# Router logits computed inside the layer norms, with the nodes as rows, in a two-block GNN and FFN kernel

### What does this kernel compute?

```
h = layernorm(x)                         # x is 6250 x 256
# first mixture, 8 experts, Wr is 256 x 8
rw = softmax(h @ Wr);  topw, topi = top_k(rw, 2);  topw = topw / sum(topw)
x = x + shared(h) + sum over the two chosen experts of topw * expert(h)
...
h = layernorm(x)
# second mixture, 4 experts, gW is 256 x 4
gates = softmax(h @ gW + gb);  topv, topi = top_k(gates, 2);  topw = softmax(topv)
x = x + shared_mlp(h) + sum over the two chosen experts of topw * expert_mlp(h)
```

### What does the change do?

`norm_stage` gets an argument `route`. Where it is given, PE's program is written out for all 49 tiles instead of looping. Behind the transposes of tile t come the products of tile t-1: `xT` of that tile is the stationary operand (two halves of 128x128) and the router's weights are the moving one (8 or 4 columns), so that the logits come out with the nodes on the partitions. Each tile has its own 8 or 4 columns of `pG`, one PSUM bank for all 49. The products of tile t-1 wait for ACT's copy of that tile to `xT`.

`router` loses its PE program, `lt`, `pL`, the loop over blocks and five of its eight semaphores. DVE fills `logits` from `pG` with one instruction over all tiles, a copy or, with a bias, an addition. For that `gb` is loaded as 128 equal rows. The load of `wr` moves ahead of norm 1. Norm and router share an outer stage that has no semaphores of its own.

```diff
-def norm_stage(nc, kit, c, a, X, add, outs, want):
+def norm_stage(nc, kit, c, a, X, add, outs, want, route=None):
...
+                    if route is not None:
+                        wr, logits = route
+                        for t in range(NT + 1):
+                            if t < NT:
+                                pe.wait_ge(normed, t + 1)
+                                pe.wait_ge(kept, t // UT * UT + ring2(t % UT))
+                                for h in range(2):
+                                    ins = nc.tensor.transpose(pT[t % UT % 2][:, h, :],
+                                                              xs[:, t % UT, h * P:(h + 1) * P], c.ident[:, :])
+                                ins.then_inc(turned, 1)
+                            if t:
+                                m = t - 1
+                                pe.wait_ge(kept, UT + m + 1)
+                                for h in range(2):
+                                    nc.tensor.matmul(logits[:, m, :], outs["sbuf"][:, h, m * P:(m + 1) * P], wr[:, h, :],
+                                                     start=(h == 0), stop=(h == 1))
+                        return
                     with pe.Fori(0, NB) as i:
...
-def router(nc, kit, c, xT, wr, E, gbias, at_f, w1, w2, gate):
+def router(nc, kit, c, pG, E, gbias, at_f, w1, w2, gate):
...
-                with pe.Fori(0, NB) as i:
-                    pe.wait_ge(kept, i + 1)
-                    for m in range(2):
-                        for k in range(2):
-                            ins = nc.tensor.matmul(pL[m][:, :], wr[:, k, :], xT[:, k, ds(i * UT * P + m * CH, CH)],
-                                                   start=(k == 0), stop=(k == 1))
-                    ins.then_inc(prod, 1)
...
-                    for k in range(UT):
-                        ins = nc.tensor.transpose(pG[:, k, :], lt[:, k * P:(k + 1) * P], c.ident[0:E, 0:E])
...
-                dve.wait_ge(put, NB + 1)
+                if gbias is None:
+                    ch.link(v.tensor_copy(logits[:, :, 0:E], pG[:, :, :]))
+                else:
+                    ch.link(v.tensor_tensor(logits[:, :, 0:E], pG[:, :, :], gbias[:, :, :].to_broadcast([P, NT, E]),
+                                            ALU.add))
...
-                    norm_stage(nc, kit, c, a, X, "input", {"sbuf": xT, "rows": slots_in, "rows_sb": rows}, "both")
                     loads(nc, kit, [(wr[:, :, :], a["L0_ffn_Wr"].rearrange("(k p) e -> p k e", p=P))])
-                    router(nc, kit, c, xT, wr, E0, None, pick, w1, w2, None)
+                    with kit.stage() as route:
+                        pG = route.ps("pG", [P, NT, E0])
+                        norm_stage(nc, kit, c, a, X, "input", {"sbuf": xT, "rows": slots_in, "rows_sb": rows}, "both",
+                                   (wr, pG))
+                        router(nc, kit, c, pG, E0, None, pick, w1, w2, None)
...
-                    (gb[:, :], a["L1_ffn_gb"])])
+                    (gb[:, 0, :], a["L1_ffn_gb"].rearrange("e o -> o e").to_broadcast([P, E1]))])
```

More of the change, by code:

```diff
@@ L1625, in _ @@
                                              accum_out=outs["sumsq"][:, m:m + 1]).then_inc(squared, 1)
-def router(nc, kit, c, xT, wr, E, gbias, at_f, w1, w2, gate):
+def router(nc, kit, c, pG, E, gbias, at_f, w1, w2, gate):
     with kit.stage() as st:
         sb, ps, sem = st.sb, st.ps, st.sem
-        lt = sb("lt", [E, UT * P])
         logits = sb("logits", [P, NT, 8])
@@ L1644, in router @@
         hit = sb("hit", [P, NT, 8])
[L1645 to L1648, removed]
+        own, asked, given = sem("own"), sem("asked"), sem("given")
         with nc.Block() as block:
-            @block.tensor
-            def _(pe):
-                with pe.Fori(0, NB) as i:
-                    pe.wait_ge(kept, i + 1)
-                    for m in range(2):
-                        for k in range(2):
-                            ins = nc.tensor.matmul(pL[m][:, :], wr[:, k, :], xT[:, k, ds(i * UT * P + m * CH, CH)],
-                                                   start=(k == 0), stop=(k == 1))
-                    ins.then_inc(prod, 1)
-                    pe.wait_ge(kept, i + 2)
-                    pe.wait_ge(put, i + 1)
-                    pe.sem_inc(passed, 1)
-                    for k in range(UT):
-                        ins = nc.tensor.transpose(pG[:, k, :], lt[:, k * P:(k + 1) * P], c.ident[0:E, 0:E])
-                    ins.then_inc(turned, 1)
             @block.vector
@@ L2327, in program @@
             gate = rest.sb("gate", [P, NT, E1])
-            gw, gb = rest.sb("gw", [P, 2, E1]), rest.sb("gb", [E1, 1])
+            gw, gb = rest.sb("gw", [P, 2, E1]), rest.sb("gb", [P, 1, E1])
             with kit.stage() as st:
@@ L2363, in program @@
                 inverse_norms(nc, kit, sumsq)
[L2364 to L2367, removed]
+                with kit.stage() as route:
+                    pG = route.ps("pG", [P, NT, E1])
+                    norm_stage(nc, kit, c, a, X, "scaled", {"sbuf": xT, "adds": rows, "scale": sumsq}, "turned",
+                               (gw, pG))
+                    router(nc, kit, c, pG, E1, gb, route.sb("pick", [P, NT, 2]), route.sb("w1", [P, NT, 1]),
+                           route.sb("w2", [P, NT, 1]), gate)
             experts_relu(nc, kit, c, a, xT, gate, X, out)
```

### What did one profiled run look like?

One profiled execution on the slowest core, in us unless ns is written; L12 is line 12 of the kernel. 1 busy time (PEld: TensorE's weight loads), 2 busy tenths in 40 slices (PEclk: granted clock), 3 DMA queues, 4 the chain that ended last, 5 costly groups with the idle time before them and its releaser, 6 DMA issues. The chain is left out here.

```text
span 6823.0 us, 88590 instructions
## 1 busy us (share of the span) xinstructions
PE 4355.4 (64%) x17087; PEld 3163.3 (46%) x17088; DVE 3327.4 (49%) x7830; ACT 827.8 (12%) x2019; POOL 3535.6 (52%) x3600
## 2 busy tenths in 40 slices
PE   1456566645566763556663399999980556667679
PEld 0334444433344442334442188888870344445435
DVE  6366666655666674656667411011016344444645
ACT  0200000020000011000000133222220000001312
POOL 3577777477777747777771150000016777774000
PEclk6777778777778887777876699999995777789789
DMA  5433333343333334333332331111115333333011
GB/s 184 130 105 104 105 105 105 97 116 104 104 105 104 105 99 115 104 104 104 104 105 69 101 108 34 63 60 47 63 51 160 103 103 103 103 102 101 1 46 43
DMA packets 335554, 642.46 MB, mean 94 GB/s; under 512 B 72564, under 2 KB 215792, under 8 KB 333680
## 3 DMA queue, kind: packets, MB, share of 16 engines
q0 software_dynamic: 175472, 478.82, 25.2%
q1 hardware_dynamic: 150464, 155.39, 7.3%
q10 hardware_dynamic: 9552, 7.61, 0.4%
HBM read 544.09 MB, written 97.86 MB: 94 GB/s over the span
## 5 line engine op out<-in xcount | busy, mean ns | idle before, releaser
L941 POOL DMA_INDIRECT rows<-table,ix x2352 | 2304.4, 980 | 741.2 <-issue 684.8
L1201 PE MATMUL acc<-rows,hot 128*128 x5856 | 1628.1, 436 | 228.0 <-DVE hot L1048 175.9
L1201 PEld LDWEIGHTS acc<-rows,hot 128*128 128x128 f32 x5856 | 1168.2, 212 | 644.1 <-issue 433.4
L1048 DVE TENSOR_TENSOR hot<-iota,drel 128x256 f32<-128x256 f32 x1464 | 617.7, 428 | 571.3 <-PE acc L1201 566.9
L1246 POOL DMA_INDIRECT rows<-emb,ix x784 | 760.4, 970 | 261.0 <-issue 229.4
L1367 PE MATMUL acc<-rows,hot 128*128 x1952 | 581.4, 460 | 340.1 <-DVE hot L1288 323.8
L1042 DVE TENSOR_TENSOR rows<-rows,pw 128x1024 f32<-128x1024 f32 x588 | 712.5, 1212 | 0.0
L1367 PEld LDWEIGHTS acc<-rows,hot 128*128 128x128 f32 x1952 | 429.3, 232 | 475.5 <-issue 401.6
L1939 PE MATMUL p<-w,xT 128*128 128x256 f32 x2496 | 558.5, 382 | 22.0 <-ACT xT L1959 22.0
L1930 PE MATMUL p<-xt,w 128*128 128x256 f32 x2496 | 553.5, 380 | 9.7 <-DMA b<-in_b2all 9.7
L1939 PEld LDWEIGHTS p<-w,xT 128*128 128x128 f32 x2496 | 469.0, 190 | 97.8 <-issue 36.8
(11 more groups left out here) (394 smaller groups left out, 4252.9 us busy)
## 6 DMA issues: line engine op xcount, KB each, us to landing
rows<-table,ix POOLq DMA_INDIRECT x2352, 2.8
xg<-slots_in SPq DMA_DIRECT2D x79, 256.0 KB, 2.8
slots_out<-ys SPq DMA_DIRECT2D x78, 256.0 KB
table<-hs SPq DMA_DIRECT2D x147, 130.0 KB, 2.1
own_row<-table SPq DMA_DIRECT2D x21, 896.0 KB, 11.4
slots_in<-zsp SPq DMA_DIRECT2D x9, 1664.0 KB, 23.0
xin<-in_x POOLq DMA_DIRECT2D x14, 896.0 KB, 5.6
rows<-emb,ix POOLq DMA_INDIRECT x784, 2.7
```

The source lines that it names most:

```text
L941: pool.indirect_dma_start(rows[:, h * GB + k, 0:RW], None, table, bass.IndirectOffsetOnAxis(ap=ix[:, h, k:k + 1], axis=0)).then_inc(landed ...
L1048: v.tensor_tensor(hot[j][:, :, :], c.iota[:, 0:P].rearrange("p (o n) -> p o n", o=1).to_broadcast([P, 2, P]), c.drel[:, ds(q * W + j * 2, ...
L1201: ins = nc.tensor.matmul(A, hot[j][:, k, :], four[:, j * 2 + k, :], start=False, stop=False, skip_group_check=True)
```

### How long did it take before?

| | us |
|---|---|
| median of three runs | 6826.47 (6823.01 to 6829.37) |
| the profiled execution | 6824.6 |
| its span, first to last instruction | 6823.0 |
| norm 1, from its first DVE instruction to its last ACT copy | 3744.8 to 3832.2 |
| router 1, to the last copy of logits | 3839.4 to 3879.1 |
| norm 2 | 6388.2 to 6463.1 |
| router 2, to the last copy of logits | 6464.6 to 6515.1 |

### What happened to the run time?

Faster: a run takes 1.2% less time than it did.

| | before | changed |
|---|---|---|
| median | 6827.92 us (6823.01 to 6830.76, 4 runs) | 6747.69 us (6745.20 to 6750.74, 4 runs) |
| the profiled execution | 6824.6 us, span 6823.0 | 6749.8 us, span 6748.1 |

The ratio is 0.9883, with a 95% interval from 0.9866 to 0.9901. The changed kernel is 80.2 us faster. The forecast was 81.0 us.

A forecast was written before the change was run, and what follows sets the result against it. Stages do not overlap, the routers being PE-DVE chains, the norms paced by DVE and the root. -38.7 - 49.7 - 0.9 + 0.1 + 2.7 + 5.5 = -81.0, giving 6745.5 us from the median; range 6735 to 6757.

The forecast's parts named there:

- The routers: From memset to search, one copy or addition replaces the PE-DVE chain: 38.7 us saved in router 1, 49.7 in router 2.
- The gaps: Behind the two routers, ten fewer semaphores to clear, at an estimated 0.095 us each: 0.9 us saved.
- The price of a pass: On PE in the norms, each product is two passes, following each other at 0.214 us at clock 0.50.
- The price of a tile: PE's work per tile in the norms rises from 0.43 to 1.29 us: transposes 0.43 plus four passes 0.86.
- The steady blocks: In both norms before the last blocks, the added PE work is hidden in idle time: zero cost.
- The last blocks: At the norms' ends the added PE work is not hidden: +2.7 us in norm 1, +5.5 in norm 2.
- The rival that gave 6737.8: PE's clock rises in the norms because PE is busy longer; tails cost 0.5 us instead of 8.2; chance 0.26.
- The dearer tile: Norm passes do not overlap, 0.362 us each, PE sets the pace: 6786; smaller version 6750 to 6757; chance 0.14.
- the slower rival: In the norms, each tile's transposes, copy and products form a chain without overlap, 3.1 us per tile: 6889; chance 0.02.
- the tails: PE work left over in the last blocks of norm 1 and norm 2, forecast to cost 8.2 us together.
- an estimated cover of only 0.3 us: In norm 1, DVE's seventh tile waits for the transposes of tile 6, forecast done 0.3 us earlier; smallest cover.

The follow-up runs named there:

- two experiments: Changed kernel with all products behind all transposes: 6811.5 us, 0.214 us per pass; changed kernel with each tile's two products made twice: 6799.5 us, 0.215 us.
- the 36.00 us without anything else: Rows from norm 1 of the changed kernel with all 98 products of a norm moved behind all its transposes; that kernel measured 6811.5 us.
- three sets: The changed kernel against the kernel before, unedited, measured three times: 6747.69, 6746.4 and 6747.5 us; ratios 0.9883, 0.9878 and 0.9891.
- the new order on ACT: Kernel before, with all ACT copies of a block ahead of the next block's root in both norms: 6814.9 us; same edit on changed kernel: 6743.6, later 6732.7.

### Why was the prediction right?

*The routers.* 38.7 and 49.7 us were forecast and measured. The chain of PE and DVE was the whole stage, and nothing took its place.

*The gaps.* 0.9 us was forecast for ten semaphores. The gap behind router 1 went from 1.38 to 1.02 us and that behind router 2 from 1.43 to 1.12, so 0.67, some 0.07 for each semaphore.

*The price of a pass.* 0.214 us, from line 843, was measured at 0.214 and 0.215 in two experiments. The Trainium skill's figure of 107 ns for a load of 128 columns ("TensorE: Matmul & The Clock Gate", section "LDWEIGHTS (loading the stationary operand)") does not hold for these fp32 passes: in the 36.00 us without anything else 171 loads follow each other, 0.21 us each.

*The price of a tile.* 1.29 us was too much; it is 1.17. The step added the transposes' own 0.43 us to the passes. In the changed kernel the products start 0.46 us after the transposes, but the next tile's transposes start 0.71 us after the products, less than four passes, so part of PE's next work begins under the last pass (3826.38 + 0.86 = 3827.24, and the next transposes start at 3827.09).

*The steady blocks.* Zero was forecast. Norm 1 is unchanged, and ACT has 1.66 us to spare ahead of its root where the prediction left it 1.5. Norm 2 has 0.1 us more per block, 0.6 in all, and 0.26 more ahead of its first root. The idle time of DVE at the loop's end went from 0.67 to 0.76 us. It is there too when the products stand behind the norm, and not when only PE's code is written out, so neither their place in the norm nor PE's written-out code is its cause. The cause stays open. That DVE's code lies elsewhere, since the change shortens it ahead of norm 2, is a guess that was not tried.

*The last blocks.* 2.7 and 5.5 us were forecast, 2.5 and 4.8 measured; the difference is the price of a tile.

*The clock.* The rival that gave 6737.8 had a chance of 0.26 and rested on PE being busy for long. With PE busy for 50 and 60 us without a break the clock stayed at 0.50, so being busy that long was not enough for these passes. The Trainium skill says in "TensorE: Matmul & The Clock Gate", Part 1, "The HAM clock gate", that sustained activity releases the slow level. The old router agrees with it, where the clock went to 1.00 after 6.0 us of products at 0.50; these passes do not, at 0.50 through 36 us alone and 60 us mixed with transposes.

*The dearer tile and the slower rival* needed 0.362 us per pass, 1.45 for four. The passes overlap also behind a wait: four of them take 1.02 us there and 0.86 us where PE did not wait.

*Luck.* The mechanism and each large term were right, but that the sum came within 1 us of the result is luck. The two errors above 0.5 us (the tails, 0.9 too high, and norm 2's blocks with their start, 0.9 too low) cancel. The saving itself was 80.2, 81.0 and 76.2 us in three sets. And the forecast took router 2 from one trace at 50.56 us, where another trace with the old router has 44.55 (see the last section).

### What carries over to other kernels?

A short chain between two engines that repeats for every block costs its full length; the same work put into an engine's idle time one stage earlier costs only what sticks out of the last block. Before such a move, count the work per block against the idle time that the timeline shows, and then go through the waits of the other engines for this one, since the smallest cover among them is less than the idle time. Here a block had 5.7 us of idle PE, but one wait had an estimated cover of only 0.3 us, and it was the wait that showed when the products became half as many again. Where an order was tuned for less work, look at it again: with another order on ACT the same two norms took 10 to 12 us less, by their stages.

### What did the runs show of the hardware?

PE's granted clock stayed at 0.50, its 1.2 GHz level, through 60 us without an idle moment, when passes with 128x128 fp32 weights and 4 or 8 moving columns were mixed with transposes, and through 36 us of such passes alone. In the kernel before it rose to 1.00 after 6.0 us of the router's passes with 448 columns.

The old router's time went with that clock. In three traces with the old routers, router 2 took 50.56, 50.58 and 44.55 us at a mean granted clock of 0.74, 0.74 and 0.84, and router 1 39.76, 41.31 and 39.24 us at 0.92, 0.88 and 0.93. For router 2 the tables of windows of the kernel before, and of the kernel before with the new order on ACT, show it:

```profile
6465.00:6515.00 50.00, 39.05 (x105) 9.23 (x105) 10.01 (x21) 0.75 (x1) 0.00 (x0) 0.74 0.00 0
```

```profile
6463.00:6507.00 44.00, 33.02 (x105) 8.51 (x105) 10.04 (x21) 0.83 (x1) 0.00 (x0) 0.84 0.00 0
```

So between these traces the old routers differ by up to 6 us, and the gain of this change with them. The changed routers took 1.0 and 0.8 us in every trace.
